# Expert row tables in two buffers, loaded two blocks ahead, with scatter targets computed before the wait for the last scatter

## The edit

`rowmeta` is twice as large, and block n uses half n & 1. SyncE requests the table of block n + 2 where it requested that of n + 1: after the tables' users of block n are done and the table before has landed. Tables 0 and 1 are requested one after the other ahead of the last stores and loads of the shared stage. GpSimd computes a block's targets in FP32 first, then waits for the block before's indirect DMAs, then casts the targets to the integer tile `trow`. It no longer ends a block with that wait, and ScalarE waits for the indirect DMAs themselves (`added`) and not for a signal of GpSimd (`row_done`). GpSimd no longer waits for `w_set`. The two last scatters into `expert_in` count on `added`, so that its first value is that of one block.

```diff
-            self.per.update(meta_loaded=16, w_link=1, w_set=1, t_link=2, t_set=1, y_scaled=1, added=16 * NBT, row_done=1)
-        self.ahead = {n: 0 if n == "added" else v for n, v in self.per.items()}
+            self.per.update(meta_loaded=16, w_link=1, w_set=1, t_link=3, t_set=1, y_scaled=1, added=16 * NBT)
+        self.ahead = dict(self.per)
...
-    rowmeta = sb("rowmeta", [P, NBT, DX - D], FP32)
+    rowmeta = sb("rowmeta", [P, 2 * NBT, DX - D], FP32)
...
+    def meta_of(n):
+        return rowmeta[:, bass.ds((n & 1) * NBT, NBT), :]
...
-        sp.wait_ge(scattered, 2 * LEFT * QT * 16)
+        sp.wait_ge(scattered, 2 * (LEFT * QT - 1) * 16)
+        sp.wait_ge(expert.sem["added"], 2 * 16)
...
         def load_meta(n):
-            until(expert, "w_link", of(expert, "w_link", n))
-            until(expert, "w_set", of(expert, "w_set", n))
-            until(expert, "t_set", of(expert, "t_set", n))
-            sp.dma_start(rowmeta[:], rows_at(n)[:, :, D:DX]).then_inc(expert.sem["meta_loaded"], 16)
+            until(expert, "w_set", of(expert, "w_set", n - 1))
+            until(expert, "t_set", of(expert, "t_set", n - 1))
+            until(expert, "meta_loaded", of(expert, "meta_loaded", n))
+            sp.dma_start(meta_of(n), rows_at(n)[:, :, D:DX]).then_inc(expert.sem["meta_loaded"], 16)
 
         def load_next(e, u, n, beside, rows):
             load_rows(n + 2)
-            load_meta(n + 1)
+            load_meta(n + 2)
 
         load_rows(0)
         load_meta(0)
+        load_meta(1)
         store_out(NSH - 2)
         load_x1(NSH - 1)
         load_rows(1)
...
         def add_rows(e, u, n, beside, rows):
             expert.until(pool, "meta_loaded", of(expert, "meta_loaded", n, 16), alone=True)
-            nc.gpsimd.tensor_tensor(filled[:], rowmeta[:, :, 4], taken[:], ALU.mult)\
+            nc.gpsimd.tensor_tensor(filled[:], meta_of(n)[:, :, 4], taken[:], ALU.mult)\
                 .then_inc(expert.sem["t_link"], 1)
             expert.until(pool, "t_link", of(expert, "t_link", n, 1), alone=True)
-            nc.gpsimd.tensor_tensor(target[:], rowmeta[:, :, 3], filled[:], ALU.add).then_inc(expert.sem["t_link"], 1)
+            nc.gpsimd.tensor_tensor(target[:], meta_of(n)[:, :, 3], filled[:], ALU.add).then_inc(expert.sem["t_link"], 1)
             expert.until(pool, "t_link", of(expert, "t_link", n, 2), alone=True)
-            nc.gpsimd.tensor_copy(taken[:], target[:])
-            nc.gpsimd.tensor_copy(trow[:], target[:]).then_inc(expert.sem["t_set"], 1)
+            nc.gpsimd.tensor_copy(taken[:], target[:]).then_inc(expert.sem["t_set"], 1)
             expert.until(pool, "t_set", of(expert, "t_set", n, 1), alone=True)
-            expert.until(pool, "w_set", of(expert, "w_set", n, 1), alone=True)
+            expert.until(pool, "added", of(expert, "added", n), alone=True)
+            nc.gpsimd.tensor_copy(trow[:], target[:]).then_inc(expert.sem["t_link"], 1)
+            expert.until(pool, "t_link", of(expert, "t_link", n, 3), alone=True)
             expert.until(pool, "y_scaled", of(expert, "y_scaled", n, 1), alone=True)
             for j in range(NBT):
                 pool.indirect_dma_start(out=out_rows, out_offset=bass.IndirectOffsetOnAxis(ap=trow[:, j:j + 1], axis=0),
                                         in_=ysc[:, j, :], in_offset=None, bounds_check=N - 1,
                                         compute_op=ALU.add).then_inc(expert.sem["added"], 16)
-            expert.until(pool, "added", of(expert, "added", n, 16 * NBT), alone=True)
-            pool.sem_inc(expert.sem["row_done"], 1)
...
-            expert.until(act, "row_done", of(expert, "row_done", n))
+            expert.until(act, "added", of(expert, "added", n))
```

More of the change, by code:

```diff
@@ L1844, in start_ahead @@
         for n, s in self.sem.items():
-            if self.ahead[n]:
+            if n != "added":
                 eng.sem_inc(s, self.ahead[n] + (self.per[n] if n in begun else 0))
@@ L2100, in _ @@
         blocks_run = table(sp, total_i, 0, NBLK)
-        until(expert, "meta_loaded", of(expert, "meta_loaded", blocks_run, 16))
+        until(expert, "meta_loaded", of(expert, "meta_loaded", blocks_run + 1, 16))
         until(expert, "x_loaded", of(expert, "x_loaded", blocks_run + 1, 16))
@@ L2149, in _ @@
                                         out_offset=bass.IndirectOffsetOnAxis(ap=last_pos[:, k, t:t + 1], axis=0),
-                                        bounds_check=X_ROWS - 1).then_inc(scattered, 16)
+                                        bounds_check=X_ROWS - 1)\
+                    .then_inc(scattered if t < LEFT * QT - 1 else expert.sem["added"], 16)
         load_weights(1, 1)
@@ L2180, in add_rows @@
                                         compute_op=ALU.add).then_inc(expert.sem["added"], 16)
-            expert.until(pool, "added", of(expert, "added", n, 16 * NBT), alone=True)
-            pool.sem_inc(expert.sem["row_done"], 1)
         experts(pool, start_expert, add_rows, halves=False)
+        expert.until(pool, "added", of(expert, "added", table(pool, total_i, 0, NBLK)), alone=True)
     @block.tensor
@@ L2462, in row_weights @@
                 expert.until(dve, "meta_loaded", of(expert, "meta_loaded", n, 16), alone=True)
-                nc.vector.scalar_tensor_tensor(eq[:], rowmeta[:, :, 0], keep["iota_e"][:, e:e + 1], rowmeta[:, :, 2], ALU.is_equal, ALU.mult)\
+                nc.vector.scalar_tensor_tensor(eq[:], meta_of(n)[:, :, 0], keep["iota_e"][:, e:e + 1], meta_of(n)[:, :, 2],
+                                               ALU.is_equal, ALU.mult)\
                     .then_inc(expert.sem["w_link"], 1)
@@ L2467, in row_weights @@
                 expert.until(dve, "y_scaled", of(expert, "y_scaled", n), alone=True)
-                nc.vector.tensor_tensor(wrow[:], eq[:], rowmeta[:, :, 1], ALU.add).then_inc(expert.sem["w_set"], 1)
+                nc.vector.tensor_tensor(wrow[:], eq[:], meta_of(n)[:, :, 1], ALU.add).then_inc(expert.sem["w_set"], 1)
         def expert_block(e, u, n, beside, rows):
```

## The computation

```python
x = x + xattn(layernorm(x), ctx, ctx, mask, Wq, bq, Wk, bk, Wv, bv, Wo, bo, 16)
xf = layernorm(x).reshape(-1, 256)
ys = geglu(xf @ Ws1 + bs1) @ Ws2 + bs2                   # shared, 512 hidden
logits = (xf @ Wr + br) / 1.5
top_val, top_idx = jax.lax.top_k(logits, 2)
w = jnp.einsum('nke,nk->ne', one_hot(top_idx, 12), softmax(top_val))
h = jnp.einsum('nd,edh->enh', xf, We1) + be1[:, None, :]
yE = jnp.einsum('enh,ehd->end', geglu(h), We2) + be2[:, None, :]   # 768 hidden
x = x + (ys + jnp.einsum('end,ne->nd', yE, w)).reshape(8, 512, 256)
```

## Baseline

| | |
|---|---|
| median of 3 runs | 1135.65 us (1134.39 to 1140.17) |
| the profiled execution | 1134.73 us, span 1132.9 us |
| TensorE matmul busy | 967.7 us (85%) |
| VectorE busy | 710.7 us (63%) |
| ScalarE busy | 569.1 us (50%) |
| GpSimd busy | 371.4 us (33%) |
| mean DMA rate | 103 GB/s |

### One profiled run, no edit

The page is one execution under the profiler, slowest core; times in us unless marked ns, Lnnn a source line. Parts: engine busy times, 40 slices in busy tenths (PEclk is TensorE's granted clock), DMA queues, the critical chain, the costliest instruction groups (busy, mean ns, idle before and its releaser), DMA issues.

```text
span 1132.9 us, 25837 instructions
## 1 busy us (share of the span) xinstructions
PE 967.7 (85%) x7515; PEld 700.2 (62%) x7515; DVE 710.7 (63%) x1840; ACT 569.1 (50%) x1276; POOL 371.4 (33%) x537
## 2 busy tenths in 40 slices
PE   5678889888897888977989698798989798997995
PEld 3232444444453337766768588686879687885884
DVE  5765768777877654647585575575556466655653
ACT  2135555555555673324434465565455565664552
POOL 5300120445435352065001334333332343433232
PEclk9789999999999998989899799898989899998898
DMA  5524315244442132158435445254234443533222
GB/s 152 138 74 106 76 50 151 84 125 109 128 101 78 38 129 68 55 201 278 154 113 171 115 103 125 48 128 117 48 61 100 123 121 49 132 74 88 39 44 44
DMA packets 107642, 117.14 MB, mean 103 GB/s; under 512 B 20124, under 2 KB 99688, under 8 KB 107376
## 3 DMA queue, kind: packets, MB, share of 16 engines
q1 hardware_dynamic: 86896, 67.96, 21.5%
q0 software_dynamic: 20064, 47.20, 17.0%
q10 hardware_dynamic: 560, 0.53, 0.1%
HBM read 73.90 MB, written 38.87 MB: 100 GB/s over the span
## 4 chain that ended last, share of the span: by engine, by line
PE 32%; issue 14%; DMA 5%; POOL 2%; DVE 2%; POOLq 1%; DVEq 0%; ACT 0%; SPq 0%; ACTq 0%
PE ff_psH L2209 20%; PE ff_psY L2220 11%; DMA ff_rowmeta<-expert_in 3%; DMA out_dram<-ff_ysc,ff_trow 2%; PE ff_psX L2194 1%; POOL expert_in L2148 1%; DVE ff_ysb L2481 0%; POOL out_dram L2178 0%; DVE ff_actl L2410 0%; ACT ff_ysc L2315 0%; DVEq L2439 0%; SPq L1958 0%; POOLq L1961 0%; DVE ff_actf L2417 0%; POOL ff_target L2170 0%
## 5 line engine op out<-in xcount | busy, mean ns | idle before, releaser
L2209 PE MATMUL ff_psH<-xh,ff_wx 128*128 128x256 f16 (+1 forms) x1872 | 292.6, 267 | 25.8 <-issue 13.9
L2209 PE MATMUL ff_psH<-xl,ff_wx 128*128 128x256 f16 (+1 forms) x936 | 241.2, 266 | 0.8 <-issue 0.8
L1122 DVE TENSOR_REDUCE fast_negm<-fast_psS 128x2 f32<-128x512 f32 x256 | 169.4, 686 | 89.4 <-PE fast_psS L513 87.6
L2209 PEld LDWEIGHTS ff_psH<-xh,ff_wx 128*128 128x128 f16 x1872 | 179.6, 100 | 51.9 <-issue 29.1
L884 ACT ACTIVATE fast_PT<-fast_psT 128x512 f32<-128x512 f32 x256 | 145.7, 598 | 73.2 <-PE fast_psT L545 72.9
L2178 POOL DMA_INDIRECT out_dram<-ff_ysc,ff_trow x78 | 124.5, 1596 | 148.3 <-ACT ff_ysc L2315 123.1
L2220 PE MATMUL ff_psY<-ff_wx,ff_acth 128*128 128x256 f16 x840 | 149.1, 283 | 26.1 <-DVE ff_actl L2410 26.1
L2417 DVE SCALAR_TENSOR_TENSOR ff_actf<-ff_psH,ff_b1T,ff_gel 128x256 f32<-128x256 f32 (+1 forms) x234 | 105.5, 454 | 104.2 <-ACT ff_gel L2275 101.2
L2275 ACT ACTIVATE ff_gel<-ff_psH,ff_b1T 128x256 f32<-128x256 f32 (+1 forms) x234 | 104.6, 450 | 71.7 <-PE ff_psH L2209 59.1
L2270 ACT ACTIVATE ff_acth<-ff_actf 128x256 f16<-128x256 f32 (+1 forms) x282 | 110.5, 392 | 59.5 <-DVE ff_actf L2417 57.7
L513 PE MATMUL fast_psS<-fast_Kz,fast_Qs 128*128 128x512 f16 x256 | 100.1, 403 | 28.9 <-DVE fast_negm L1122 21.5
(11 more groups left out here) (266 smaller groups left out, 1619.6 us busy)
## 6 DMA issues: line engine op xcount, KB each, us to landing
ff_st<-in_L_ffn_We_dram POOLq DMA_DIRECT2D x12, 1536.0 KB, 7.2
ff_xrow<-expert_in SPq DMA_DIRECT2D x41, 256.0 KB
ff_st<-in_L_ffn_We_dram POOLq DMA_DIRECT2D x12, 768.0 KB, 8.7
fast_Qs<-qstk SPq DMA_DIRECT2D x48, 128.0 KB
fast_xbuf<-in_x_dram SPq DMA_DIRECT2D x8, 512.0 KB, 5.1
fast_words<-in_mask_BxSxS_bk_dram SPq DMA_DIRECT2D x8, 512.0 KB, 3.9
fast_xres<-in_x_dram SPq DMA_DIRECT2D x8, 512.0 KB, 4.2
out_dram<-fast_x1s SPq DMA_DIRECT2D x8, 512.0 KB, 5.3
```

Of the source, the lines that this page charges most:

```text
L1122: nc.vector.tensor_reduce(negm[:, two(b), t, 2 * p:2 * p + 2], src, AX.X, ALU.max, negate=True).then_inc(sem["max_done"], 1)
L2209: mm = nc.tensor.matmul(psH[j % stage.banks][:, (half + 1) * NB - rows:(half + 1) * NB], a[:, dt, lo:lo + P], x[:, dt, NB - rows:], start= ...
```

## On the chip

Change in run time: -2.9%.

The changed kernel takes 1107.12 us (median; 1096.09 to 1108.87) against 1137.91 us (1134.39 to 1142.50) for the kernel before, all runs of both taken: a ratio of 0.9707, 95% interval 0.9632 to 0.9782. It is faster by about 31 us; about 38 were forecast. The profiled execution took 1108.87 us.

A forecast was written before the change was run, and what follows sets the result against it. TensorE was taken to set the expert stage's pace, stalled at boundaries by the row-table chain. From 1135.65 us, 40 saved and 3 added gave about 1098 us, 8 times in 10 between 1089 and 1113.

The forecast's parts named there:

- the chain through scatter, targets and table: Expert boundaries: scatter landing, GpSimd's targets, then table load stall VectorE and TensorE; cutting it removes VectorE's 8 waits, 37.6 us.
- 40 us for seven stalls: Expert stage: TensorE's waits plus half-speed work after them go, together about 40 us, all on the path setting the end.
- TensorE's seven waits for the low activations: Expert stage: these waits, 26.1 us, should go together with VectorE's waits for the row table.
- 2.05 us of half-speed work: TensorE's second-layer matmuls after each gap run slow, costing 2.05 us per stall, 14 us for seven.
- 3 us lost at the start: SyncE waits some 5.7 us for table 0 before requesting table 1, delaying the last shared block's x1 load; 3 us taken off.
- What stays hidden: ScalarE still waits for the previous scatter before scaling rows, 4 times, 7.6 us before, hidden behind TensorE's three free banks.
- The slower kernel that was feared: SyncE's row loads queue behind table waits; 39 blocks each lose 1.3 us or more at transposes, about 1146 us; slower 0.02.

The follow-up runs named there:

- all four kernels with the range check: Against the kernel before, range check added: whole change 1104.60 us; two buffers alone 1114.31; GpSimd's new order alone 1116.40; whole change, table 1 requested later 1101.93.

## Looking back

### Why the prediction was nearly right, and where it was too large

**Main cause: the row table's single buffer and GpSimd's late targets held up TensorE at five expert boundaries, and the change removed both.** At these boundaries, where an expert begins with a half block, the kernel before stopped TensorE until the row table had been loaded again, and that load could not be asked for before GpSimd had worked out the targets, which it did only after its last scatters had landed. Over five such boundaries, the time from the end of one expert's last block to the end of the next expert's first full block was 26.93, 28.24, 27.44, 25.75 and 27.57 us before, 135.9 in all, and 20.59, 21.10, 20.59, 20.81 and 20.22 after, 103.3 in all. That is 32.6 us, beside a measured gain of 30.8 us (1137.91 to 1107.12 us). In a second set of executions, of the change with a range check on the loaded block number added, the boundaries took 105.2 us, 30.7 less than before, and the gain was 28.7 us (1133.34 to 1104.60 us).

**The forecast that the chain through scatter, targets and table would be cut: right, but it is two chains.** The prediction followed one chain, to VectorE's row weights. With two table buffers alone VectorE waited for no table, and the kernel still took 1114.3 us against 1104.6 with everything. The second chain: GpSimd's late targets send the half block's scatters out late, ScalarE may not overwrite the scaled rows before they land (27.2 us of waiting in that run), and the next block's GELU starts late. With one table buffer, and only GpSimd's targets moved ahead of its wait for the scatters, the kernel took 1116.4 us, and VectorE's waits for the table were still 19.5 us. Either part is worth 17 to 19 us, both 29, and not the 36 of their sum, so the two overlap.

**40 us for seven stalls: too large; this is the term that was mis-sized.** The forecast added TensorE's seven waits for the low activations, 26.1 us, and 2.05 us of half-speed work behind each. Two of the seven waits were short ones (1.64 and 0.44 us) inside one block at the start, and did not each cost a second price of 2.05 us for half speed. The long ones are five, 4.53, 5.51, 5.37, 3.41 and 5.19 us, 24.0 in all. Their blocks took 97.6 us where five steady ones take 61.15 (5 x 12.23); less the 24.0 and 1.9 of other waits that is 10.6 us, 2.1 per stall, of which the half clock makes about 9.3 (estimated as half of TensorE's busy time at 0.50 in these blocks); so the price by itself was right. Of 24.0 + 10.6 = 34.6 the five boundaries gave 32.6; most of the rest went into the half blocks, which grew by 1.1 us together. The start's stall was worth 3.1 us (38.4 us before, 35.3 with the second table's load moved back, from the last shared block to the end of expert 1's first block). So the whole term was 35.7 and not 40 us.

**3 us lost at the start: right in size, but not by its reason.** The forecast was that the wait for the first table's landing, some 5.7 us, would delay the last x1 load. The second table's request stands behind the landing of the first and ahead of the last x1 load; VectorE's wait for x1 rose from 1.7 to 4.6 us. With that one load moved back the wait was 1.9 us and the kernel 1101.9 us in place of 1104.6. But the first table landed in 2.0 us and not in 5.7 (chain of waits of the changed kernel):

```profile
609.63 1.99 DMA ff_rowmeta<-expert_in
```

The x1 load went out 5.40 us after the first table's request, where it was 2.68 before. The 3 us were not worked out from the 5.7, and that they fit is in part luck. This loss cancels the 3.1 us of the start's stall, so the net effect of the change on the start is nil.

**What stays hidden: right.** ScalarE's direct wait for the scatters was forecast to stay behind TensorE's free banks. It was 5.4 us in the changed kernel, and the blocks behind the boundaries took the steady 12.23 us.

**The slower kernel that was feared: it did not come.** The forecast's strongest rival was that the row loads would queue behind the table's new waits and cost 1.3 us at each of 39 blocks. TensorE waited once for rows, 0.7 us (0.6 before). (The rival's 1146 us leave out the 3 us that the forecast adds elsewhere; with them its sum is 1149.)

**The rest is open.** With the sizes above, 35.7 us gained and 3 lost make 32.7 us; the medians fell by 30.8 us, and by 28.7 in the second set. Part of the rest is lost at four gaps for which the profile shows no wait, in the first blocks of the four experts that begin with a full block. These four blocks, gaps included, took 66.8 us in the kernel before, 73.0 in the first profile of the change and 68.6 in that of its repetition with the range check. The largest difference is one gap of 3.70 us where the repetition has 1.29 and the kernel before 0.85 in the same block, with half clock behind it. The stretch in the changed kernel:

```profile
947.20:952.00 4.80, 4.80 (x23) 3.42 (x24) 1.04 (x2) 0.89 (x2) 3.54 (x5) 0.50 0.50 58
```

In this gap and block the first profile lost 18.96 - 13.85 = 5.1 us against the repetition. The trace's DMA view of the gap has little but single packets of the instruction queues:

```profile
q8 instruction: 1, 0.02, 1.8%
q14 instruction: 1, 0.01, 0.9%
```

That would fit code being loaded, and the Trainium skill, page "Runtime: NRT & Kernel Launch", section "Instruction fetch mechanics", says that a taken branch to code that isn't held makes an engine wait for a load of it. But another of the four such gaps (823.25 us, 3.71 us) shows no such packet, and no run took the branches away: the cause of the gaps, and whether the range check's shift of the code or chance made this one short in the repetition, stay open. In all four kernels with the range check it was short (1.3 to 1.8 us).

### What to carry to other kernels

When a small table is reloaded into one buffer, its reload waits for the slowest of its readers and for all that this reader does first; a second buffer of 64 bytes a partition, and an engine that does its next arithmetic ahead of its wait for a transfer, took 31 to 33 us from five boundaries; either of the two alone took 17 to 19 us from the kernel. Count a stall by the blocks it lengthens, with the slow clock behind it, and not by the number of waits in the list. A load that is moved ahead also moves ahead of something: here the second table's wait delayed a load of 256 KB that was on the path, by 3 us.

### What the runs showed of the hardware that was not expected

In the changed kernel the 41 loads of the 8 KB table took 1.7 to 7.4 us, with a median of 1.8. The six that were requested some 3 us after 2.3 MB of weight loads took 5.4 to 7.4 us, the other 35 at most 3.5. So an early request does not make the load shorter; it leaves time for it. Behind the weight loads it took 5.68 us at the boundary of the kernel before, where the DMA engines were 89% busy, and 7.97 us in the kernel with one buffer where only GpSimd's targets were moved ahead. No run moved the weight loads away, so that they are the cause is not shown. The tile's answer in the changed kernel:

```profile
DMA to landing us min/median/max: 1.7/1.8/7.4
```

The Trainium skill, page "DMA: Bandwidth & Descriptors", section "Issuing engines are not separate DMA queues", says that queues of different engines share the same 16 DMA engines; the 7.97 us of the table's load from SyncE beside GpSimd's weight loads agree. In that kernel the request came 4.3 us sooner than before, and the table only 2.0 us sooner.
